# The window products of a warp stage laid out channel by channel

### What does this kernel compute?

```python
x = x + _L0_conv_ref(_gn(x), L0_conv_w_in, L0_conv_b_in, L0_conv_w_out, L0_conv_b_out, 16)
x = x + _L1_conv_ref(_gn(x), L1_conv_w_f1, L1_conv_b_f1, L1_conv_w_f2, L1_conv_b_f2, L1_conv_w_v, L1_conv_b_v)

def _L1_conv_ref(u, w_f1, b_f1, w_f2, b_f2, w_v, b_v):
    B, CIN, COUT, H, W, HEADS = (8, 128, 128, 256, 256, 32)
    CI = COUT // HEADS                     # 4 channels a head
    hmid = relu(conv1x1(u, w_f1, b_f1))
    flow = conv1x1(hmid, w_f2, b_f2)       # an x and a y offset for each head and pixel
    value = conv1x1(u, w_v, b_v)
    grid = base_grid(H, W) + flow
    return periodic_bilinear(value by head, grid)
```

### Which lines change?

The window in SBUF stays as it was, rows of four channels each. TensorE now reads it channel by channel: for each of the two heads of an instruction, four runs of 36 values, each value four f32 elements after the last. Its output in PSUM holds channel by channel, with each head at the start of a half bank. VectorE multiplies in that order, the hats in y repeated over the channels, and the reduction reads each 36 values side by side instead of with a step of four elements. The counts of instructions and elements are the same.

```diff
@@ VectorE, warp_unit @@
-                    hats = hy[:, k, u, heads.start * YW:heads.stop * YW].rearrange("p (j y) -> p j y", j=CP)
-                    dve.tensor_tensor(prod[:, q % 2, :].rearrange("p (j y c) -> p j y c", j=CP, c=CI),
-                                      pair_bank[q % 2][:, :, 0:2 * YW * CI].rearrange("p j (y c) -> p j y c", c=CI),
-                                      hats.unsqueeze(3).to_broadcast([P, CP, 2 * YW, CI]), ALU.mult
+                    hats = hy[:, k, u, heads.start * YW:heads.stop * YW].rearrange("p (h y) -> p h y", y=YW)
+                    columns = pair_bank[q % 2][:, :, :].rearrange("p j (a s) -> p (j a) s", a=2)[:, :, 0:YW * CI]
+                    dve.tensor_tensor(prod[:, q % 2, :].rearrange("p (h c y) -> p h c y", c=CI, y=YW),
+                                      columns.rearrange("p h (c y) -> p h c y", c=CI),
+                                      hats.unsqueeze(2).to_broadcast([P, 2 * CP, CI, YW]), ALU.mult
                                       ).then_inc(prod_ready, 1)
...
                     dve.tensor_reduce(warped[:, k, u, heads, :],
-                                      prod[:, q % 2, :].rearrange("p (h y c) -> p h c y", y=YW, c=CI), X, ALU.add
+                                      prod[:, q % 2, :].rearrange("p (h c y) -> p h c y", y=YW, c=CI), X, ALU.add
                                       ).then_inc(reduced, 1)
@@ TensorE, window_part @@
                 for j in range(CP):
-                    ins = nc.tensor.matmul(pair_bank[q % 2][:, j, 0:2 * YW * CI].rearrange("p (a y) -> p a y", a=2),
+                    rows = win_v[:, k, g * CP + j, :, u * BR * CI:u * BR * CI + YW * CI]
+                    ins = nc.tensor.matmul(pair_bank[q % 2][:, j, :].rearrange("p (a s) -> p a s", a=2)
+                                           [:, :, 0:YW * CI].rearrange("p a (c y) -> p a c y", c=CI),
                                            hx[:, q % 2, j, :],
-                                           win_v[:, k, g * CP + j, :, u * BR * CI:u * BR * CI + YW * CI],
+                                           rows.rearrange("p a (y c) -> p a c y", c=CI),
                                            start=True, stop=True)
```

### Where does the old version spend its time?

One profiled execution on the slowest core, in us unless ns is written; L12 is line 12 of the kernel. 1 busy time (PEld: TensorE's weight loads), 2 busy tenths in 40 slices (PEclk: granted clock), 3 DMA queues, 4 the chain that ended last, 5 costly groups with the idle time before them and its releaser, 6 DMA issues.

```text
span 24255.6 us, 356846 instructions
## 1 busy us (share of the span) xinstructions
PE 16870.3 (70%) x75816; PEld 11606.1 (48%) x75816; DVE 18118.5 (75%) x37463; ACT 9226.7 (38%) x24331; POOL 12076.1 (50%) x12390
## 2 busy tenths in 40 slices
PE   5777533777777777777667774337777767777777
PEld 4555422544444454444445553334444444544444
DVE  5444523999999999999854445239999979999998
ACT  2333211444444444444333332124444434444444
POOL 0000000777777777777600000017777777777777
PEclk8888766888888988888878887668888888888888
DMA  2000255222222222222210003542222222222222
GB/s 79 25 26 26 99 162 142 36 36 36 36 36 35 36 36 36 36 36 36 50 57 26 26 25 114 161 130 36 36 36 35 35 31 35 35 36 35 36 36 32
DMA packets 3363110, 1233.49 MB, mean 51 GB/s; under 512 B 2154915, under 2 KB 3336998, under 8 KB 3353894
## 3 DMA queue, kind: packets, MB, share of 16 engines
q1 hardware_dynamic: 2966310, 1122.68, 19.3%
q0 software_dynamic: 395776, 102.11, 4.9%
HBM read 758.52 MB, written 464.91 MB: 50 GB/s over the span
## 4 chain that ended last, share of the span: by engine, by line
DVE 44%; issue 18%; PE 16%; DMA 8%; SPq 6%; POOL 4%; ACT 3%; DVEq 1%; ACTq 0%; POOLq 0%
DVE space_a L995 12%; DVE warped L1007 11%; PE banks L1095 6%; SPq L485 4%; POOL near L629 4%; DMA space_b<-in_x 3%; DVE space_a L906 3%; DMA space_a<-x_scratch 3%; DMA near<-neighbour_table,idx 2%; PE bank L1144 2%; DVE space_a L1028 2%; PE bank L1136 2%; PE bank L1090 2%; DVE space_b L1036 2%; PE banks L1232 1%
## 5 line engine op out<-in xcount | busy, mean ns | idle before, releaser
L629 POOL DMA_INDIRECT near<-neighbour_table,idx x12288 | 11991.4, 976 | 12138.5 <-issue 12040.4
L1232 PE MATMUL banks<-space_b,hx 128*128 128x288 f32 x20480 | 6965.4, 468 | 3829.8 <-DVE space_a L995 2994.8
L1392 ACT ACTIVATE hx<-bank,x_bias_t 128x128 f32<-128x128 f32 x10240 | 3198.5, 363 | 8926.5 <-PE bank L1221 8891.1
L1232 PEld LDWEIGHTS banks<-space_b,hx 128*128 128x128 f32 x20480 | 3947.5, 214 | 5068.0 <-issue 3186.2
L1007 DVE TENSOR_REDUCE warped<-space_a 128x16 f32<-128x576 f32 x5120 | 6005.2, 1173 | 18.9
L995 DVE TENSOR_TENSOR space_a<-banks,space_a 128x576 f32<-128x576 f32 x5120 | 3819.4, 746 | 1232.8 <-issue 1033.1
L1221 PE MATMUL bank<-hmid,wrep 128*128 128x128 f32 x20480 | 3997.5, 322 | 0.0
L1221 PEld LDWEIGHTS bank<-hmid,wrep 128*128 128x128 f32 x20480 | 2952.0, 208 | 689.3 <-issue 163.0
L1397 ACT ACTIVATE hx<-hx 128x256 f32<-128x256 f32 x5120 | 2133.9, 417 | 161.9
L1153 PE MATMUL banks<-wv,space_a 128*128 128x128 f32 x4096 | 775.8, 371 | 1636.7 <-DVE entries L812 1625.4
L1095 PE MATMUL banks<-space_b,win 128*128 128x256 f32 x4096 | 1403.9, 504 | 321.5 <-ACT space_b L1293 321.5
(11 more groups left out here) (133 smaller groups left out, 17504.6 us busy)
## 6 DMA issues: line engine op xcount, KB each, us to landing
neighbour_table<-entries SPq DMA_DIRECT2D x2048, 128.0 KB, 2.0
space_b<-window_table SPq DMA_DIRECT2D x5120, 48.0 KB
near<-neighbour_table,idx POOLq DMA_INDIRECT x12368, 2.3
space_a<-in_x SPq DMA_DIRECT2D x32, 2048.0 KB, 7.7
space_b<-in_x SPq DMA_DIRECT2D x256, 256.0 KB, 2.8
x_scratch<-space_b SPq DMA_DIRECT2D x256, 256.0 KB, 2.2
space_a<-x_scratch SPq DMA_DIRECT2D x32, 2048.0 KB, 7.5
space_a<-x_scratch SPq DMA_DIRECT2D x128, 512.0 KB, 3.6
```

The costliest lines, as they stand in the source:

```text
L629: pool.indirect_dma_start(near[:, k, u, h, :], None, tables[b][h // TH], bass.IndirectOffsetOnAxis(idx[:, k, u, h:h + 1], 0)).then_inc(gat ...
L1232: ins = nc.tensor.matmul(pair_bank[q % 2][:, j, 0:2 * YW * CI].rearrange("p (a y) -> p a y", a=2), hx[:, q % 2, j, :], win_v[:, k, g * CP ...
L1392: ins = nc.scalar.activation(hx[:, q % 2, j, :], bank[q % 2][:, j * P:(j + 1) * P], ACT.Abs, bias=x_bias_t[:, k, g * CP + j:g * CP + j + 1 ...
```

### How long did it take before?

| | |
|---|---|
| time, median of 3 runs | 24242.18 us (24239.47 to 24242.24) |
| span of the profiled execution | 24255.6 us |
| PE busy | 16870.3 us (70%) |
| VectorE (DVE) busy | 18118.5 us (75%) |
| ScalarE (ACT) busy | 9226.7 us (38%) |
| GpSimd (POOL) busy | 12076.1 us (50%) |
| mean granted TensorE clock, 8,000 to 13,000 us | 0.87 |

### What was predicted before the run?

The prediction took GpSimd's gathers to bound the warp stage at 61.4 us a unit, with VectorE's 2.2 ms nearly all off the path, some 20 us to gain, and TensorE just at the edge: 24,220 us, range 24,120 to 25,400.

### Did it help?

Slower: a run takes 1.2% more time than it did.

The changed kernel took 24537.81 us (median of 4 runs, 24528.42 to 24545.83), the kernel before on the same chip 24240.83 us (24235.5 to 24242.24): ratio 1.0123, 95% interval 1.0111 to 1.0135. It is slower by 1.2%. The time lies inside the range of the forecast, but the likeliest case, no change, was not what came.

What follows compares the result with a forecast made beforehand.

Steps and rivals of the forecast that it cites:

- the likeliest case, no change: Whole kernel: the same time, 24,220 us, with the gathers still setting the pace; chance 0.48.
- the gathers set the pace of the kernel before: Warp stage: GpSimd issues without pause, 48 gathers and 61.4 us a unit; VectorE waits for them at each unit's end.
- VectorE's reduction would shed 0.43 us a step: VectorE's reduction of 576 inputs: from 1,174 to about 747 ns, over 5,120 steps 2.2 ms of VectorE time.
- this would bring almost nothing: Warp stage: nearly none of VectorE's 2.2 ms lies on the path, since the gathers stay.
- VectorE's index would come earlier at the start of each batch: Start of each batch: VectorE's late index can shorten, some 20 us in all.
- the gather's 1.28 us: GpSimd in the warp stage: time per gather, 48 gathers a unit, giving 61.4 us a unit.
- TensorE's step would grow to 2.6 to 2.9 us: TensorE's window matmuls: 0.8 to 1.1 us more on 1.82 us a step if the read slows like VectorE's or doubles.
- the sum of TensorE's unit: TensorE in the warp stage: 53 to 58 us a unit plus about 3 of other matmuls, at the edge of 61.4.
- the slower case: Whole kernel: the change makes it slower; chance 0.39.
- the low granted clock: TensorE's unit: goes over 61.4 us where the clock is below full, as its mean of about 0.87 says it often is.
- The prediction's strongest rival: TensorE's stepped read costs 2 times or more; TensorE limits at about 65 us a unit, 25,200 us; no separate chance given.
- A read four times as slow: TensorE's stepped read: a fourfold cost would go far past the range; no chance given.

### Why was the prediction wrong?

The change made the kernel 1.2% slower because TensorE's window matmuls, reading a moving operand with 16 bytes between columns, went from 1.14 to 2.20 us a step and made TensorE the engine that sets the pace of the warp stage: 62.3 us a unit, where the GpSimd gathers had set 61.4. With that read alone added to the kernel before it took 24,698 us against 24,244; with that read alone put back in the changed kernel the matmuls were as short as before (470 ns in the mean of their records; 468 before, 686 changed), TensorE waited 508 us in 2,000, and the time was 24,395 us.

- That the gathers set the pace of the kernel before: right. With half of them left out it fell from 24,244 to 23,471 us, and the changed kernel by only 48 us.
- That VectorE's reduction would shed 0.43 us a step: right, 1,174 to 744 ns, 5,120 times, 2.2 ms. That this would bring almost nothing: right for the cause given. With half the gathers gone and TensorE's read cheap, the saving was worth 1,254 us; under all the gathers, 25 us at most.
- That VectorE's index would come earlier at the start of each batch, some 20 us in all: right in direction, too large. With TensorE's read put back, GpSimd's pauses there fell from 21.7 to 14.6 us, by 7. But the prediction had no term for what came with it: that kernel took 24,395 us, 151 us more than before. A shorter reduction moved VectorE's other work against the gathers. A gather takes longer when VectorE is then reading two operands from SBUF, and in that order more time met: 553 us over 943 ns each in all, where it had been 404. With one such operation, the differences for the hats, replaced by one that reads a single operand, it took 24,147 us. The prediction took the gather's 1.28 us as a constant; it is 1.25 us and what VectorE adds. In the changed kernel itself this plays no part (416 us in all, and TensorE sets the pace).
- That TensorE's step would grow to 2.6 to 2.9 us if the read slowed as VectorE's did: right, at its upper end, 2.89 us. The column takes 1.77 ns. No row of TensorE stood behind it: a ratio of VectorE was carried over, 1.77 against 1.04 ns an element, without its working (the rows shown give 1.84 and 1.02, a growth of 0.9 us). It held because both engines slow to about the same time an element, which was not known.
- The step that failed is the next one, the sum of TensorE's unit: "53 to 58 a unit, plus about 3 us of other matmuls: at the edge of 61.4". By its upper figure that is 61, just under the gathers, and the forecast of no change rests on it. The 20 steps are 57.8 us; the rest was mis-sized, 4.5 us and not 3. Other matmuls make only 2.3 us of it: the step that holds the two for the next unit's hidden layer is 0.86 us longer, that with the eight for its offsets 0.84, the transposes add 0.44 and the count of points outside the window 0.12. The other 2.2 us are a wait that the sum did not have, and what follows it. Once a unit ScalarE makes the hats in y in two operations of 2.6 us, together longer than the step that TensorE can be ahead, and TensorE runs dry for 1.35 us. The changed kernel's timeline shows it (what stands in brackets is the idle time before, and what ended it):

```profile
10049.05 2.59 ACT L1377 ACTIVATE space_a<-space_a 128x2880 f32<-128x2880 f32 x1
...
10051.67 2.60 ACT L1379 ACTIVATE space_a<-space_a 128x2880 f32<-128x2880 f32 x1
...
10055.29 2.29 PE L1234 MATMUL banks<-space_b,hx 128*128 128x288 f32 x4 [1.35 <-ACT hx L1400]
```

After that pause the granted clock, 1.00 until 10,057 us, stands at its lower level (1.2 GHz) to 10,060 us, and the small matmuls of the next step take 1.22 us where they took 0.71. The step with the pause came to 4.5 us and the one behind it to 3.5, against 2.89:

```profile
10053.22 0.71 PE L1222 MATMUL bank<-hmid,wrep 128*128 128x128 f32 x4
...
10057.83 1.22 PE L1222 MATMUL bank<-hmid,wrep 128*128 128x128 f32 x4
10058.84 2.23 PE L1234 MATMUL banks<-space_b,hx 128*128 128x288 f32 x4
```

```profile
10058.00:10059.00 1.00, 1.00 (x5) 1.00 (x6) 0.97 (x2) 0.00 (x0) 0.69 (x2) 0.50 0.60 79
```

- So the unit came to 57.8 + 2.3 + 2.2 = 62.3 us and not to 56 to 61. Without the last term it would be 60.1 us, still under the gathers: an estimate from these rows, for no run took the wait away. The wait could be seen beforehand: TensorE stood 96.9 us in 2,000 behind ScalarE in the kernel before. And the margin was under 1% by the prediction's own upper figure; at such an edge the slower case deserved a chance above its 0.39, against 0.48 for no change.
- That the low granted clock would add to TensorE's time: hardly. The mean rose from 0.89 to 0.97 in the window from 10,000 to 12,000 us, when TensorE's pauses were gone; what was left of the lower level cost some 0.6 us a unit, the step behind the pause. It acts on the other matmuls alone: from one window matmul to the next it is 509 ns at the upper level and 513 ns at the lower with the new read, and 243 and 480 ns with the read side by side (medians over the whole traces).
- The prediction's strongest rival had TensorE's read at 2 times or more and the unit at 65 us, 25,200 us in all. The cost came as it says, but the 65 does not follow: by the prediction's own sum a doubled read gives 58 + 3 = 61 us, and measured were 62.3. A read four times as slow, named as a risk beyond the range, did not come. That the time fell inside the range, which reached from 24,120 to 25,400 us, says little.

On the pages: the Trainium skill, "Advanced Engine Details and Errata", section "SBUF Cachelines", says that SBUF has cachelines of 16 bytes and that one needs at least two hits to absorb the access latency. The trace agrees on both engines: with 16 bytes between elements VectorE's reduction took 1,174 ns for 576, where it took 744 side by side, and TensorE 1.77 ns a column; with 8 bytes TensorE lost 3% (1.87 against 1.82 us a step).

The Trainium skill, "SBUF — State Buffer", section "Who interferes with whom", says that a VectorE instruction with two SBUF inputs contends with a GpSimd instruction that reads SBUF, and that one with at most one SBUF input, outside the 2-port modes, does not. The runs agree for an indirect gather, which takes its indices from SBUF: with TensorE's read put back, those that met such an operation stood 115 ns over 943 on average, the others 0.9 ns. They also agree on the reduction with one input that took the place of the differences: with it the mean gather fell from 988 to 967 ns.

### What carries over to other kernels?

A change of layout that makes one engine's access dense often makes another's sparse: price both per element from the rows, and put the new sum of every engine, with its waits for the others, beside the pace of the stage before counting any saving. Where the new sum of an engine comes within a few per cent of the pace, expect it to win, since the sum leaves out waits like the one for ScalarE here, and what the granted clock does after them. An engine that only issues transfers can be the full one with a busy share of 0.76; look for gaps of one constant size, and at what its neighbour on SBUF does, before taking its duration as fixed.

### What was not expected of the hardware?

TensorE reading f32 columns 16 bytes apart took 1.77 ns a column (0.51 us for 288), and VectorE's reduction at the same distance comes to about the same: (1,173 - 480) / (576 - 192) = 1.80 ns an element from two of its shapes in the kernel before. And this pace of TensorE does not follow its clock. From the start of one window matmul to that of the next in a step, where the granted clock stood at one level throughout, the medians are:

| the read | upper level | lower level |
|---|---|---|
| side by side (kernel before) | 243 ns | 480 ns |
| 8 bytes between columns (half the gathers) | 254 ns | 480 ns |
| 16 bytes between columns (changed kernel) | 509 ns | 513 ns |

So the wide read costs TensorE a factor of 2.1 at the upper level and 7% at the lower. It seems to be the pace of reading SBUF and not of either engine; these numbers fit that, but no run shows it by itself.

The mean granted clock went up with TensorE's load, 0.89 to 0.97. The gathers were slowed by where VectorE's other operations fell against them: the same operations with two operands in SBUF, at other moments, cost the gathers 404 us in one kernel and 553 us in another. In the latter the differences for the hats made 267 us of it, some 340 ns for each gather that met them, and the copy under a mask at the end of the combining met 256 gathers, as many as there are units, and cost them 89 us.
